# DLRM tower: last dense layer's weights applied on VectorE, partition sum by one product with a column of ones

## The diff under test

Unit 6 no longer multiplies by `WT3`. When the first half of `M2` is there, VectorE multiplies it in place by its column of `WT3` (a scalar per partition); when the second half is there, VectorE multiplies it by its column and adds the first half, in one operation. TensorE then multiplies the sum by a column of ones, one product in place of two. A new semaphore, `m_scaled`, hands over. The ones are set by a memset early in VectorE's program, so the counts that wait for the zeroed buffers go up by one.

```diff
@@
+        ONES = sb("ONES", [P, 1])
@@
+        m_scaled = sem("mlp_output_weighted")
@@ sync engine
-            sp.wait_ge(s_zero, 1)
+            sp.wait_ge(s_zero, 2)
...
-            sp.wait_ge(s_zero, 4)
+            sp.wait_ge(s_zero, 5)
@@ vector engine, mlp(c, m)
                 if m < 4:
                     dve.wait_ge(m_high, 4 * c + m + 1)
                     TT(M1L[:, m, :], M1[:, m % 2, :], M1H[:, m, :].bitcast(F32), ALU.subtract).then_inc(m_low, 1)
+                if m == 4:
+                    dve.wait_ge(m_drained, place(c, 4) + 1)
+                    nc.vector.tensor_scalar(M2[:, 0, :], M2[:, 0, :], WT3[:, 0:1], None,
+                                            op0=ALU.mult).then_inc(m_scaled, 1)
+                if m == 5:
+                    dve.wait_ge(m_drained, place(c, 5) + 1)
+                    dve.wait_ge(m_scaled, 2 * c + 1)
+                    nc.vector.scalar_tensor_tensor(M2[:, 0, :], M2[:, 1, :], WT3[:, 1:2], M2[:, 0, :],
+                                                   op0=ALU.mult, op1=ALU.add).then_inc(m_scaled, 1)
@@ vector engine, start
             nc.vector.memset(WTDS, 0.0).then_inc(s_zero, 1)
+            nc.vector.memset(ONES[:, :], 1.0).then_inc(s_zero, 1)
@@ tensor engine, mlp(c, m), unit 6
                 else:
-                    pe.wait_ge(m_drained, place(c, 5) + 1)
-                    for q in range(TOP2 // P):
-                        last = MM(out[0:1, :], WT3[:, q:q + 1], M2[:, q, :], start=(q == 0), stop=(q == 1))
-                    last.then_inc(m_filled, 1)
+                    pe.wait_ge(m_scaled, 2 * c + 2)
+                    MM(out[0:1, :], ONES[:, :], M2[:, 0, :], start=True, stop=True).then_inc(m_filled, 1)
```

## The computation

```python
e = jnp.stack([tbl_f[ids[:, f]] for f in range(39)], axis=1)   # 2048 x 39 x 16, "for" written short
z = _L0_rec_ref(e, L0_rec_W0, L0_rec_W1)                       # two interaction layers -> 2048 x 256
...
h = jnp.concatenate([z, dense_ctx], axis=1)                    # 2048 x 272
h = jnp.maximum(h @ W_top1 + b_top1, 0.0)                      # 272 -> 512
h = jnp.maximum(h @ W_top2 + b_top2, 0.0)                      # 512 -> 256
y = h @ W_top3                                                 # 256 -> 1, no bias
return y
```

## Baseline

| | |
|---|---|
| time, median of 3 | 873.43 us |
| the profiled execution's own time | 872.3 us |
| its span in the trace | 870.5 us |
| TensorE busy over the span | 807.8 us (93%) |
| VectorE busy | 597.2 us (69%) |
| ScalarE busy | 525.8 us (60%) |
| GpSimd busy | 559.6 us (64%) |
| TensorE busy, 844 to 859 us | 15.00 of 15.00 us |
| VectorE busy, 844 to 859 us | 5.37 of 15.00 us |
| TensorE busy, 866 to 870.5 us | 1.88 of 4.50 us |

### One profiled run, no edit

The page is one execution under the profiler, slowest core; times in us unless marked ns, Lnnn a source line. Parts: engine busy times, 40 slices in busy tenths (PEclk is TensorE's granted clock), DMA queues, the critical chain, the costliest instruction groups (busy, mean ns, idle before and its releaser), DMA issues.

```text
span 870.5 us, 15687 instructions
## 1 busy us (share of the span) xinstructions
PE 807.8 (93%) x5830; PEld 652.0 (75%) x5830; DVE 597.2 (69%) x947; ACT 525.8 (60%) x1061; POOL 559.6 (64%) x485
## 2 busy tenths in 40 slices
PE   0377899999999999999999999999999999999998
PEld 0344568787878888787878787878788887878885
DVE  3877885858686877767686858586868777583221
ACT  2444565757566675758474757576666757574634
POOL 5777787877878787878787877878787850000000
PEclk9999999999999999999999999999999999999999
DMA  8141012121211111111111121212121101000000
GB/s 246 35 148 47 5 28 40 22 47 19 50 14 38 26 31 33 32 36 28 39 29 39 24 45 21 47 17 51 15 47 17 31 8 50 15 22 15 20 1 0
DMA packets 36986, 32.17 MB, mean 37 GB/s; under 512 B 16955, under 2 KB 33611, under 8 KB 36654
## 3 DMA queue, kind: packets, MB, share of 16 engines
q1 hardware_dynamic: 21114, 24.86, 9.7%
q0 software_dynamic: 15392, 3.97, 6.1%
q10 hardware_dynamic: 404, 2.34, 0.9%
HBM read 20.61 MB, written 0.01 MB: 24 GB/s over the span
## 4 chain that ended last, share of the span: by engine, by line
PE 70%; DVE 7%; POOL 6%; SPq 5%; issue 4%; ACT 4%; DMA 3%; ACTq 0%
PE side_b L883 14%; PE acc L830 8%; PE acc L832 8%; PE acc L831 8%; PE ring L811 7%; POOL X L390 6%; SPq L334 5%; DVE ZL L619 3%; PE side_a L877 2%; DMA XB<-X 2%; DVE OH L647 2%; PE side_c L846 2%; PE side_b L877 2%; PE side_c L838 2%; PE side_b L879 2%
## 5 line engine op out<-in xcount | busy, mean ns | idle before, releaser
L390 POOL DMA_INDIRECT X<-tbl,idx x481 | 559.4, 1163 | 152.1 <-issue 146.3
L405 ACT ACTIVATE Z<-ring 128x512 f32<-128x512 f32 (+1 forms) x416 | 248.9, 600 | 105.8 <-PE ring L803 57.6
L611 DVE CAST ZH<-Z 128x1024 fp32r<-128x1024 f32 x192 | 134.2, 699 | 152.9 <-ACT Z L405 151.1
L619 DVE TENSOR_TENSOR ZL<-Z,ZH 128x1024 fp32r<-128x1024 f32 x192 | 233.8, 1218 | 1.8
L830 PE MATMUL acc<-ZH,W0H 128*128 128x512 f32 x384 | 222.3, 579 | 10.1 <-DVE ZL L619 10.0
L883 PEld LDWEIGHTS side_b<-G,W 128*128 128x128 f32 x1248 | 153.5, 192 | 7.4 <-ACT G L465 0.2
L811 PE MATMUL ring<-XT,SEL 117*128 117x512 bf16 x384 | 155.4, 407 | 0.8 <-ACT Z L405 0.8
L883 PE MATMUL side_b<-G,W 128*128 128x128 f32 x1248 | 154.2, 275 | 0.0
L832 PE MATMUL acc<-ZH,W0L 128*128 128x512 f32 x384 | 152.3, 396 | 0.0
L831 PE MATMUL acc<-ZL,W0H 128*128 128x512 f32 x384 | 151.5, 395 | 0.0
L830 PEld LDWEIGHTS acc<-ZH,W0H 128*128 128x128 f32 x384 | 76.1, 198 | 22.5 <-DVE ZL L619 20.3
(11 more groups left out here) (127 smaller groups left out, 1056.1 us busy)
## 6 DMA issues: line engine op xcount, KB each, us to landing
XB<-X SPq DMA_DIRECT2D x512, 20.0 KB
idxb<-sids SPq DMA_DIRECT2D x16, 512.0 KB, 4.0
X<-tbl,idx POOLq DMA_INDIRECT x481, 5.1
W<-w1t SPq DMA_DIRECT2D x1, 2496.0 KB, 9.0
G<-w ACTq DMA_DIRECT2D x1, 1472.0 KB, 15.6
idxb_extra<-xids SPq DMA_DIRECT2D x1, 960.0 KB, 20.8
G<-sel SPq DMA_DIRECT2D x1, 526.5 KB
WT2S<-wt SPq DMA_DIRECT2D x1, 512.0 KB, 8.6
```

The costliest lines, as they stand in the source:

```text
L390: nc.gpsimd.indirect_dma_start(out=X[:, t % 2, f * D:(f + 1) * D], out_offset=None, in_=tables[f], in_offset=bass.IndirectOffsetOnAxis(ap= ...
L405: A(Z[0:rows, zslots(g).start + k, :], ring[u % BANKS][0:rows, :], ACT.Square).then_inc(z_done, 1)
L611: nc.vector.tensor_copy(ZH[:, slots(g), :], Z[:, zslots(g), :]).then_inc(zh_done, 1)
L619: TT(ZL[:, slots(g), :], Z[:, zslots(g), :], ZH[:, slots(g), :].bitcast(F32), ALU.subtract).then_inc(zl_done, 1)
```

## Measured

The changed kernel takes 871.2 us (median of 6, 869.8 to 872.29) against 874.04 us (median of 6, 873.17 to 874.8) in the same comparison.

What follows compares the result with a forecast made beforehand. The prediction took TensorE's full queue in the final dense layers as the bound: 873.4 us minus 2.6 us for chunks one to three and 0.04 us for the fourth gives 870.8 us, range 869.9 to 872.3.

Steps and rivals of the forecast that it cites:

- TensorE bounds the stage, and what leaves its queue shortens the time: Dense layers at the end: TensorE waits once, 0.9 us, from 812 us, so instructions removed shorten time unless new waits appear.
- One product keeps two instructions, and two give back 0.87 us: Last layer, per chunk: two of four TensorE instructions go, each advancing the queue by 0.43 us, about 0.87 us together.
- Three chunks gain 3 x 0.87 = 2.6 us: Chunks one to three: the product stands behind the next chunk's first layer, so each gains 0.87 us freely.
- The fourth chunk is a wash: Fourth chunk, last Relu to product: VectorE's new step and handover add 0.83 us against 0.87 us saved, about zero.
- The strongest way to slower: Fused operation takes 1.2 us, in-order waits hold the next chunk's low parts, tail loses 0.5 us: 875.4 us; slower 0.04.
- The start costs nothing: At the kernel's start: the extra memset is too small to count.

## Looking back

### Why the prediction was right in time, and wrong about one chunk

The main cause of the gain: in the last stage TensorE's queue is full (before, one wait of 0.9 us from 812 us to the end), and the change takes two of the last layer's four instructions per chunk out of it. That gave back 0.86 us in each of the second and third chunk, 0.31 us in the first and, net of VectorE's new step on the path, 0.07 us in the fourth. With the two instructions put back, and VectorE still applying the weights, the kernel took 874.4 us, 0.11% to 0.29% above the kernel before (873.02 us beside it): the whole gain, 871.2 against 874.04 us, was gone.

- **TensorE bounds the stage, and what leaves its queue shortens the time: right.** From the last hidden Relu of the second chunk to the last copy it took 48.26 us before and 46.17 us after. With the change in the fourth chunk alone, where the three products inside the queue stay as they were, it took 48.26 us.
- **One product keeps two instructions, and two give back 0.87 us: right.** The product's share of the queue fell from 1.81 to 0.95 us. A product of unrounded float32 with 512 columns takes two instructions here and advances the queue by 0.86 us, one of rounded float32 a single one and 0.23 us, nearly four times less. The Trainium skill, on the page FP8 and Floating Point Precision, section TensorE Precision Notes, counts four passes through the array for true float32. The trace comes near that, with 0.86 / 0.23 = 3.7.
- **Three chunks gain 3 x 0.87 = 2.6 us: over-sized; this is the step that missed.** The traces show 0.31 + 0.86 + 0.86 = 2.03 us. The prediction looked for what is ready last behind the product and named the low part of the hidden layer, made by VectorE, with 0.9 us of slack. That holds for the third chunk: after the change VectorE ended that part at 860.69 us, 0.9 us before the quarter that needs it began at 861.61 us. Behind the first chunk's product stands a block of outer products that needs copies of 20 KB each which SyncE issues one after another, 16 of them in 9.99 us; they were there about 0.3 us ahead of need before (an estimate from the last issue and the delay after), and the queue, 0.87 us earlier, ran into them: 0.49 us of new wait, and the chunk gave back 0.31 us. With these blocks moved one unit later in both kernels the wait was gone, and the stretch fell by 2.65 us from one to the other, which is the prediction's sum; the kernel before gained nothing from that move by itself (0.9995 to 1.0013).
- **The fourth chunk is a wash: right, with two errors that partly cancel.** The fused multiply-add took 0.75 us and not 0.69 us, but the handover from ScalarE to VectorE cost 0.02 us and not 0.14 us. From the last Relu to the copy of the output it was 2.74 us before and 2.67 us after.
- **The strongest way to slower did not come.** It asked for a fused operation of 1.2 us and for VectorE's in-order waits to hold up the next chunk. The operation took 0.75 us, and the trace shows no new wait for the hidden layer's low part.
- **The start costs nothing: not contradicted.** With the ones set at the start and nothing else changed the ratio was 0.9999 (0.9989 to 1.0009).

The forecast time of 870.8 us is close to the measured 871.2 us, although the end of the kernel gave 0.5 us less than forecast. In part that is luck: the forecast counted from 873.4 us, and the kernel before took 874.04 us beside the change; and the difference of the medians, 2.8 us, is larger than the 2.1 us that the traces account for, and 2.1 us is what the ratio of 0.9976 gives. The rest is within the scatter of the part ahead of the last hidden Relu of the second chunk, which ran nearly the same instructions and still ended between 820.1 and 823.8 us in seven executions. So the closeness of the time is no proof of the sum; the stretches in the traces are what tell.

### What to carry to other kernels

Before you count time taken out of a full queue as gained, look at every instruction behind the place, at each of its occurrences, and compare its slack with the time taken out; a transfer that lands ahead of need, here by an estimated 0.3 us, shows as no wait at all until the queue moves up. Read a change of a few tenths of a per cent from a fixed point near it to the end, since the part ahead of it may scatter by more than the change is worth. A product that makes a single row of outputs still took 0.86 us of the matrix engine's queue here, so a weighting by a column can go to an engine that idles, if it comes off the path.

### What the hardware showed that was not expected

- VectorE's multiplication of 128x512 float32 by a scalar for each partition took 0.49 us, its subtraction of two tensors 0.69 us, its fused multiply-add 0.75 us. The Trainium skill, on the page VectorE: DVE Perf Modes, section The perf-mode tier table, puts float32 in SBUF with one tensor source at twice the rate of two, for 2048 elements. The trace agrees in direction, 0.49 against 0.69 us for 512 elements, a ratio of 1.4.
- A VectorE operation began 0.02 us after the ScalarE operation it waited for had ended, a TensorE product 0.14 us after the VectorE or ScalarE operation it waited for.
